# Four-layer block on eight cores: last tile in another PSUM bank, first normalisation on VectorE, late selectors, new instruction orders

## The chip, the cores and the metric

The kernel runs on all 8 cores of one Trainium2 chip. Each core takes 8 of the 64 batches (512 rows) and needs nothing from the others. The metric is device time in microseconds (us) of the slowest core. TensorE is called PE in the profile, VectorE DVE, ScalarE ACT, GpSimd POOL, and SyncE SP; SP issues all transfers.

## The reference

Four residual layers follow one another: an attention over the context, a feed-forward layer with quantised weights, a second attention with low-rank projections, and a mixture of eight experts of which two are chosen for a row. `g_xattn` and `g_ffn` are small gate vectors.

```python
x = x + jnp.tanh(g_xattn[0]) * _L0_xattn_ref(_layernorm(x, axis=-1), ctx_512, ctx_512)
x = x + jnp.tanh(g_ffn[0]) * _L0_ffn_ref(_layernorm(x, axis=-1), L0_ffn_gate_w, ...)
x = x + jnp.tanh(g_xattn[1]) * _L1_xattn_ref(_layernorm(x, axis=-1), ctx_512, L1_xattn_Wq, ...)
x = x + jnp.tanh(g_ffn[1]) * _L1_ffn_ref(_layernorm(x, axis=-1), L1_ffn_gate_w, ...)

# in the expert layer; comb holds a row's two gates, zero for the other experts
h = jax.nn.silu(jnp.einsum('td,ehd->teh', xf, w1) + b1)
y = jnp.einsum('teh,edh->ted', h, w2) + b2
out = jnp.einsum('ted,te->td', y, comb)
```

## The kernel before, in words

A core holds its 512 rows as four tiles of 128 (`t` = 0 to 3). Tile `t` uses the buffers of parity `t % 2`. All five engines have their own program, written as small functions (`a_...` first attention, `f_...` quantised feed-forward, `l_...` second attention, `e_...` experts), and `in_order` at the end of each engine's block sorts the calls by a table of numbers: `(a_trans, (11, 22, 41, 60))` puts the transposes of tile 0 to 3 at places 11, 22, 41 and 60. An engine runs its calls strictly in this order; between engines there are semaphores. So the tables alone set which tile's work lies beside which, and the four layers of different tiles overlap.

The second attention's weights are first multiplied together on the chip, in four groups of heads: `u_product`, `v_product`, `a_product`, `b_product` on PE, each emptied from bank 2 by ACT (`u_out`, `v_out`, `wa_high`, `wb_high`) and, for the last two, DVE (`wa_low`, `wb_low`). Group 2 and 3's weights are loaded into the buffers of group 0 and 1, so `head_query(2)` and `head_out(2)` on SP wait for `wb_low(0)`. `keep_warm` is 36 matmuls of zeros that fill PE while it has nothing else.

Numbers are kept in two half-precision parts: a high one by ACT, a low one by DVE or POOL (`w2_high` and `w2_low` for the experts' output weights, `l_plow` and `l_clow` on POOL for the second attention).

`bias_parts` on POOL makes three parts of the feed-forward bias. After the third (`q_bias` reaches 10) `bias_in` on SP copies them with six small transfers into `bgv`, which the first `f_prod` needs. `l_keys` on POOL multiplies `kTs` and `kT` by the rotary tables.

At the end `e_outp(0..2)` accumulates a tile's output in bank 6 for all tiles, and `e_final` on DVE adds it to the rows and lets SP write them out. `e_outp(0)` of tile `t` waits until `e_final` of tile `t-1` has emptied the bank (`e_x`).

## Time and profile before

| what | us |
|---|---|
| the two runs shown | 159.12, 160.27 |
| their median | 159.7 |
| the profiled execution, whole | 159.85 |
| its span, slowest core (core 5) | 158.0 |
| spans of the eight cores | 155.0 to 158.0 |
| busy on core 5: PE, DVE, ACT, POOL | 142.2, 113.8, 113.4, 90.6 |

Times within the trace count from the first instruction of core 5. A row of the timeline gives start, length, engine, line, operation, tile written and read, the number of instructions merged, and in brackets how long the engine stood idle before and who released it. A merged group of matmuls overlaps with the next by a little, since the ends of matmuls are modelled. "issue" is idle time for which the trace names no releaser.

### The profile page before, as it was taken

The page shows a single profiled execution, that of the slowest core. Times are in us where ns is not written, and L with a number is a line of the kernel's source. Part 1 is how long each engine was busy: PE and PEld are TensorE (multiplying, and loading weights), DVE is VectorE, ACT ScalarE, POOL GpSimd, SP SyncE. Part 2 cuts the span into 40 slices and gives each one's busy share as a digit, 9 for nine tenths or more (in the row PEclk, how much of TensorE's full clock was granted, in tenths as well). Part 3 has the DMA queues.
Part 4 walks back from the last instruction along what each step waited for, and adds up shares of the span by engine and source line. Part 5 has one row for each costly group of instructions (what it writes and reads, how often), then busy time and mean ns, then how long its engine had stood idle before and what let it go on. Part 6 is the DMA issues. An engine that isn't in the chain of part 4 may idle for free.

```text
span 158.0 us, 4446 instructions; the slowest of 8 cores (155.0 to 158.0 us)
## 1 busy us (share of the span) xinstructions
PE 142.2 (90%) x1670; PEld 105.0 (66%) x1670; DVE 113.8 (72%) x274; ACT 113.4 (72%) x218; POOL 90.6 (57%) x167
## 2 busy tenths in 40 slices
PE   2956999998899999999995799999899999999983
PEld 0233636746736757877774567778489999999972
DVE  6578788879579969989782697937967777954331
ACT  3427999998999468774674998877749989546420
POOL 6506460881457696774617247786548477485750
PEclk9999999999999999999999999999999999999999
DMA  4799999992279970000597000000000000010000
GB/s 90 148 297 350 317 247 325 249 417 87 65 184 278 266 271 7 4 0 2 177 248 306 7 0 4 4 0 4 2 4 0 0 6 4 0 39 0 33 33 33
DMA packets 6948, 17.83 MB, mean 113 GB/s; under 512 B 2000, under 2 KB 3536, under 8 KB 6160
## 3 DMA queue, kind: packets, MB, share of 16 engines
q1 hardware_dynamic: 6928, 17.56, 37.5%
q8 instruction: 13, 0.21, 0.6%
q14 instruction: 7, 0.06, 0.1%
HBM read 17.00 MB, written 0.52 MB: 111 GB/s over the span
## 4 chain that ended last, share of the span: by engine, by line
PE 66%; ACT 11%; DVE 8%; DMA 6%; issue 5%; SPq 1%; DVEq 0%
PE bank L1431 9%; PE bank L1474 9%; DMA arena<-in_w 6%; PE bank L1259 6%; PE bank L1372 5%; PE bank L1201 4%; PE bank L1064 4%; PE bank L1307 3%; PE bank L1356 3%; PE bank L1046 3%; ACT arena L809 2%; PE bank L1074 2%; ACT wgv L752 2%; PE bank L1202 2%; PE bank L1228 2%
## 5 line engine op out<-in xcount | busy, mean ns | idle before, releaser
L213 POOL TENSOR_TENSOR arena<-arena,half 128x1 f32<-128x1 f32 x16 | 10.7, 671 | 15.3 <-DVE arena L202 15.3
L1431 PE MATMUL bank<-arena,w1T 128*128 128x128 f16 x264 | 16.3, 219 | 0.0
L686 POOL TENSOR_TENSOR arena<-arena 128x512 f16<-128x512 f32 (+1 forms) x12 | 12.6, 1058 | 5.3 <-ACT arena L969 5.3
L1474 PE MATMUL bank<-w2T,arena 128*128 128x256 f16 x132 | 15.5, 272 | 0.0
L1431 PEld LDWEIGHTS bank<-arena,w1T 128*128 128x128 f16 x264 | 15.2, 98 | 0.1
L1259 PE MATMUL bank<-arena,wA 128*128 128x128 f16 x192 | 12.5, 220 | 2.4 <-issue 1.7
L1032 PE MATMUL bank<-wA 128*128 128x512 f16 x36 | 11.7, 456 | 3.1 <-DVE wA L1540 3.1
L1259 PEld LDWEIGHTS bank<-arena,wA 128*128 128x128 f16 x192 | 11.2, 98 | 3.7 <-issue 3.5
L1474 PEld LDWEIGHTS bank<-w2T,arena 128*128 128x128 f16 x132 | 12.7, 98 | 1.4
L1626 DVE TENSOR_REDUCE arena<-bank 128x8 f32<-128x512 f32 x16 | 10.7, 686 | 3.7 <-PE bank L1109 3.7
L702 POOL TENSOR_TENSOR arena<-arena 128x512 f16<-128x512 f32 x8 | 8.7, 1098 | 7.5 <-ACT arena L903 7.3
L230 ACT ACTIVATE arena<-xs,arena 128x256 f32<-128x256 f32 x16 | 9.6, 600 | 4.4 <-POOL arena L215 4.2
L694 POOL TENSOR_TENSOR arena<-arena 128x512 f16<-128x512 f32 x8 | 9.6, 1209 | 5.2 <-ACT arena L921 5.2
L957 ACT ACTIVATE arena<-bank,late 128x128 f32<-128x128 f32 x44 | 12.3, 386 | 0.3 <-PE bank L1431 0.3
L1841 DVE SCALAR_TENSOR_TENSOR arena<-arena,bank 128x512 f32<-128x512 f32 (+1 forms) x12 | 7.4, 641 | 6.4 <-PE bank L1453 6.3
L969 ACT ACTIVATE arena<-arena 128x512 f16<-128x512 f32 (+1 forms) x12 | 7.1, 624 | 6.2 <-DVE arena L1841 6.2
L1372 PE MATMUL bank<-wB,arena 128*128 128x256 f16 x96 | 11.3, 273 | 0.0
L1372 PEld LDWEIGHTS bank<-wB,arena 128*128 128x128 f16 x96 | 9.1, 98 | 1.0
L1752 DVE SCALAR_TENSOR_TENSOR arena<-bank,arena 128x512 f16<-128x512 f32 x8 | 5.5, 688 | 5.7 <-ACT arena L879 5.6
L1201 PE MATMUL bank<-wgv,arena 128*128 128x512 bf16 x32 | 9.5, 380 | 0.0
L809 ACT ACTIVATE arena<-bank 128x512 f32<-128x512 f32 x16 | 8.7, 601 | 0.2 <-PE bank L1133 0.2
L1032 PEld LDWEIGHTS bank<-wA 128*128 128x128 f16 x36 | 3.8, 112 | 7.1 <-DVE wA L1540 3.0
(206 smaller groups left out, 385.4 us busy)
## 6 DMA issues: line engine op xcount, KB each, us to landing
arena<-in_w SPq DMA_DIRECT2D x3, 1024.0 KB, 10.7
arena<-in_Wq SPq DMA_DIRECT2D x4, 512.0 KB, 9.2
arena<-in_Wo SPq DMA_DIRECT2D x4, 512.0 KB, 10.9
arena<-in_Cq SPq DMA_DIRECT2D x4, 384.0 KB, 8.9
arena<-in_w1T SPq DMA_DIRECT2D x1, 1408.0 KB, 8.4
arena<-in_w2T SPq DMA_DIRECT2D x1, 1408.0 KB, 12.8
halves<-in_halves SPq DMA_DIRECT2D x1, 1280.0 KB, 15.1
arena<-in_Dq SPq DMA_DIRECT2D x4, 192.0 KB, 8.5
```

The source lines that it names most:

```text
L213: g.tensor_tensor(ln.rs[:, p, :], ln.ve[:, p, :], half[:, :], ALU.pow).then_inc(ln.rstd, 1)
L230: a.activation(dst, src, ACT.Identity, scale=ln.rs[:, p, :], bias=ln.sh[:, p, :]).then_inc(ln.xn, 1)
L686: g.tensor_tensor(hs[:, p, 1, part], hf[:, p, part], hs[:, p, 0, part], ALU.subtract).then_inc(e_hs, 1)
L809: a.activation(PT1[:, p, j], bank[4 + j % 2][:, :], ACT.Exp, scale=8.0 ** -0.5 / (S_Q * S_K)).then_inc(a_exp, 1)
L957: last = a.activation(sh4[:, p, j * P:(j + 1) * P], bank[HID4[(p + c) % 2]][:, (j - j0) * P:(j - j0 + 1) * P], ACT.Silu, bias=b1c[:, j:j + ...
L1032: pe.matmul(bank[2][:, :], warm[:, 0:P], warm, start=True, stop=True)
L1201: pe.matmul(dst, xqT[:, p, c, :], wgv[:, c, cols], start=(c == 0), stop=False)
L1259: last = pe.matmul(bank[1][:, k * P:(k + 1) * P], wA[:, wp, c, pair * P:(pair + 1) * P], xT3[:, p, xp, c, :], start=(n == 0), stop=(n == 5))
L1372: last = pe.matmul(bank[7][:, 0:D], cT[:, p, cp, k, :], wB[:, wp, k, :], start=(k == 0 and n == 0), stop=(k == PAIRS1 - 1 and n == 2))
L1431: last = pe.matmul(bank[HID4[(p + c) % 2]][:, (j - j0) * P:(j - j0 + 1) * P], w1T[:, wp, k, j * P:(j + 1) * P], xT4[:, p, xp, k, :], start ...
L1474: last = pe.matmul(bank[6][:, 0:D], hs[:, p, hp, j * P:(j + 1) * P], w2T[:, wp, j, :], start=False, stop=(j == EB - 1 and n == 2))
L1626: v.tensor_reduce(mx1[:, p, gp, 8 * b:8 * b + 8], bank[MAX1[j % 2 if t < 2 else 0]][:, :].rearrange("p (k n) -> p k n", k=8), AX.X, ALU.ma ...
```

## The change

1. `OUT4 = [6, 6, 6, 7]`: the output of the last tile accumulates in bank 7 instead of 6. Its first `e_outp` waits for the fourth `e_cte` (bank 7 read by ACT) and no longer for `e_final` of tile 2.
2. The normalisation of tile 0 in the first layer moves from ACT to DVE (`a_normalise`); it needs the reciprocal deviation, not the shift. ACT does tiles 1 to 3.
3. The bf16 identity `idb` (32 KB) moves from the `halves` constants to the `early` ones. The waits for `halves` before `f_trans`, `f_htrans` and `e_combT` go. `halves` (1280 KB, now 1248 KB) is issued after the last group of head weights instead of after the second.
4. All five order tables are new.

```diff
-EARLY = dict(g=4, ident=P, id16=P // 2, keymask=8, rowhalf=2)
+EARLY = dict(g=4, ident=P, id16=P // 2, idb=P // 2, keymask=8, rowhalf=2)
-HALVES = dict(idb=P, sel1=PAIRS1 * P, ...)
+HALVES = dict(sel1=PAIRS1 * P, ...)
+        OUT4 = [6, 6, 6, 7]
...
-        def normalise(a, ln, read):
-            def f(t, p):
+        def normalise(a, ln, read, first=0):
+            def f(n, p):
+                t = n + first
+                p = t % 2
+                if first and n == 0:
+                    a.wait_ge(ln.xn, ln.base + first)
...
+            def a_normalise():
+                v.wait_ge(ln1.rstd, 1)
+                dst = ln1.out[:, 0, :].rearrange("n (g k i) -> n k g i", k=8, g=4)
+                src = xs[:, 0, :].rearrange("n (k g i) -> n k g i", k=8, g=4)
+                v.tensor_scalar(dst, src, ln1.mv[:, 0, 0:1], ln1.rs[:, 0, :], ALU.subtract, ALU.mult).then_inc(ln1.xn, 1)
...
                     pe.wait_ge(e_hs, 3 * t + c + 1)
-                    if t and c == 0:
+                    if c == 0 and 0 < t < TILES - 1:
                         pe.wait_ge(e_x, t)
+                    elif c == 0 and t:
+                        pe.wait_ge(e_cte, TILES)
...
-                        pe.matmul(bank[6][:, 0:D], cT16[0:3 * GATES, p], ...
+                        pe.matmul(bank[OUT4[t]][:, 0:D], cT16[0:3 * GATES, p], ...
...
SP:
-                (head_query, (10, 13, 18, 22)),
-                (head_out, (11, 14, 20, 23)),
+                (head_query, (10, 13, 15, 22)),
+                (head_out, (11, 14, 20, 21)),
-                (halves_in, (15,)),
+                (halves_in, (23,)),
POOL:
-                (zero_corners, (0, 11)),
+                (zero_corners, (6, 7)),
-                (bias_parts, (16, 18, 22)),
+                (bias_parts, (22, 23, 26)),
DVE:
-                (w2_low, (182, 187)),
+                (w2_low, (148, 153)),
```

What the tables move, at three places.

PE, where the four weight products of head group 1 end and the feed-forward layer begins. `L1150` (`L1155` in the changed kernel) is `a_weighted`, `L1074` (`L1079`) is `b_product`, `L1201` (`L1205`) is `f_prod`. Before:

```order
L1133 MATMUL bank<-arena 128x256 x4
L1150 MATMUL bank<-arena 32x4x64 x4
L1074 MATMUL bank<-arena 64x256 x4
L1150 MATMUL bank<-arena 32x4x64 x4
L1201 MATMUL bank<-wgv,arena 128x512 x2
```

In the changed kernel:

```order
L1138 MATMUL bank<-arena 128x256 x4
L1155 MATMUL bank<-arena 32x4x64 x8
L1079 MATMUL bank<-arena 64x256 x4
L1205 MATMUL bank<-wgv,arena 128x512 x2
L1206 MATMUL bank<-bgv,arena 128x512
```

`b_product(1)` stood between the two halves of `a_weighted` of tile 3; now it stands behind both.

SP, from the constants to the third and fourth group of head weights. Before:

```order
L446 DMA halves<-in_halves 128x5120
L430 DMA tables<-in_tables 128x256
L452 DMA bgv<-bpart 1x16x128 x6
L414 DMA arena<-in_Dq 96x512
L415 DMA arena<-in_Cq 96x1024
L417 DMA arena<-in_ET 64x2x64 x2
L438 DMA kTs<-in_kTs 128x512
L424 DMA arena<-in_Wq 128x1024
```

In the changed kernel:

```order
L419 DMA arena<-in_Dq 96x512
L420 DMA arena<-in_Cq 96x1024
L422 DMA arena<-in_ET 64x2x64 x2
L435 DMA tables<-in_tables 128x256
L457 DMA bgv<-bpart 1x16x128 x6
L439 DMA kT<-in_kT 128x512
L443 DMA kTs<-in_kTs 128x512
L429 DMA arena<-in_Wq 128x1024
```

The first three of these belong to group 2 and wait for `wb_low(0)`; they and the tables now stand ahead of the six bias transfers.

PE, the last rows. `L1453` (`L1454`) is `e_spread`, `L1471` and `L1474` (`L1474` and `L1477`) are `e_outp`. Before:

```order
L1453 MATMUL bank<-arena,halves 128x128 x4
L1474 MATMUL bank<-w2T,arena 128x256 x9
L1453 MATMUL bank<-arena,halves 128x128 x3
L1471 MATMUL bank<-b2s,arena 128x256
L1474 MATMUL bank<-w2T,arena 128x256 x33
```

In the changed kernel:

```order
L1454 MATMUL bank<-arena,halves 128x128 x8
L1474 MATMUL bank<-b2s,arena 128x256
L1477 MATMUL bank<-w2T,arena 128x256 x33
L1454 MATMUL bank<-arena,halves 128x128 x3
L1474 MATMUL bank<-b2s,arena 128x256
L1477 MATMUL bank<-w2T,arena 128x256 x33
```

The 34 matmuls of tile 2 now run in one piece; the last three spreads still stand directly ahead of tile 3's.

## Rows read from the trace of the kernel before

**Rows 1.** The page: span, busy time and share of each engine.

```profile
span 158.0 us, 4446 instructions; the slowest of 8 cores (155.0 to 158.0 us)
...
PE 142.2 (90%) x1670; PEld 105.0 (66%) x1670; DVE 113.8 (72%) x274; ACT 113.4 (72%) x218; POOL 90.6 (57%) x167
```

**Rows 2.** Stages: length, busy us of PE, PEld, DVE, ACT, POOL, PE clock, DMA.

```profile
25.60:47.00 21.40, 19.57 (x192) 13.24 (x193) 16.75 (x41) 20.33 (x32) 11.15 (x28) 1.00 0.70 202
...
84.00:108.00 24.00, 20.99 (x359) 15.12 (x357) 14.62 (x24) 18.69 (x33) 15.10 (x17) 1.00 0.11 41
```

**Rows 3.** Timeline of PE, the tail.

```profile
150.66 0.33 PE L1453 MATMUL bank<-arena,halves 128*128 128x128 bf16 x3
151.50 0.27 PE L1471 MATMUL bank<-b2s,arena 96*128 96x256 bf16 x1 [0.50 <-DVE xs L1848]
```

**Rows 4.** Timeline of PE, waits between 72 and 115 us.

```profile
74.90 0.42 PE L1277 MATMUL bank<-kbd,arena 128*64 128x128 f16 x8 [0.20 <-DVE wB L1589]
...
85.81 0.34 PE L1259 MATMUL bank<-arena,wA 128*128 128x128 f16 x3 [1.67 <-issue]
...
87.84 0.42 PE L1277 MATMUL bank<-kbd,arena 128*64 128x128 f16 x8 [0.69 <-ACT arena L879]
88.66 1.54 PE L1259 MATMUL bank<-arena,wA 128*128 128x128 f16 x24 [0.39 <-DVE arena L1752]
...
92.31 0.84 PE L1307 MATMUL bank<-arena,kbd 128*128 128x512 f16 x3 [0.26 <-ACT arena L898]
...
112.47 0.82 PE L1356 MATMUL bank<-arena,vbd 128*128 128x512 f16 x3 [0.36 <-DVE arena L1785]
...
114.22 0.81 PE L1356 MATMUL bank<-arena,vbd 128*128 128x512 f16 x3 [0.26 <-issue]
```

**Rows 5.** Timeline, first 16 us: first transpose on PE; one normalisation, tanh on ACT.

```profile
9.31 0.62 PE L1093 MATMUL bank<-early,arena 128*128 128x128 f16 x8 [1.39 <-DMA early<-in_early]
...
10.89 0.20 ACT L741 ACTIVATE gT<-early 128x4 f32<-128x4 f32 x1
...
15.60 0.59 ACT L230 ACTIVATE arena<-xs,arena 128x256 f32<-128x256 f32 x1
```

**Rows 6.** Timeline of PE around the end of head group 1.

```profile
45.25 1.08 PE L1074 MATMUL bank<-arena 128*64 128x256 f32 x8 [0.34 <-DVE wA L1583]
46.26 0.69 PE L1150 MATMUL bank<-arena 128*32 128x256 f32 x8
46.88 0.61 PE L1201 MATMUL bank<-wgv,arena 128*128 128x512 bf16 x2
```

**Rows 7.** Timeline: ACT and PE at the weight products of group 2.

```profile
51.30 0.39 ACT L765 ACTIVATE arena<-bank 128x256 f32<-128x256 f32 x1
...
52.69 0.61 PE L1054 MATMUL bank<-arena 128*128 128x128 f32 x4
```

**Rows 8.** Timeline of DVE and POOL near 100 us.

```profile
99.44 1.62 DVE L1853 SCALAR_TENSOR_TENSOR w1T<-arena,w1T 128x1408 f16<-128x1408 f32 x1
...
99.96 2.05 POOL L694 TENSOR_TENSOR arena<-arena 128x512 f16<-128x512 f32 x1 [1.32 <-ACT arena L921]
...
101.97 1.09 POOL L702 TENSOR_TENSOR arena<-arena 128x512 f16<-128x512 f32 x1
```

**Rows 9.** Timeline: wb_low(0) on DVE, transfers on SP, first key product on POOL.

```profile
35.24 0.69 DVE L1589 SCALAR_TENSOR_TENSOR wB<-bank,wB 128x512 f16<-128x512 f32 x1 [0.38 <-ACT wB L780]
...
36.38 4.67 SPq L452 DMA_DIRECT2D bgv<-bpart  x6
...
41.16 0.49 SPq L414 DMA_DIRECT2D arena<-in_Dq  x1
...
43.56 0.58 SPq L438 DMA_DIRECT2D kTs<-in_kTs  x1
...
50.95 1.26 POOL L631 TENSOR_TENSOR arena<-kTs,tables 128x512 f32<-128x512 f32 x1
```

**Rows 10.** Transfers: operation, KB each, median us from issue to landing.

```profile
bgv<-bpart SPq DMA_DIRECT2D x6, 4.0 KB, 1.7
```

More of the change, by code:

```diff
@@ L104, in build @@
         id16 = early[:, early_at["id16"]].bitcast(F16)
+        idb = early[:, early_at["idb"]].bitcast(BF16)
         keymask = early[:, early_at["keymask"]].bitcast(F16).rearrange("p (c k) -> p c k", c=4)
@@ L111, in build @@
         bgvf = late[0:16, late_at["bgv"]]
-        idb = halves[:, halves_at["idb"]].bitcast(BF16)
         sel1 = halves[:, halves_at["sel1"]].bitcast(BF16).rearrange("p (a b) -> p a b", a=PAIRS1)
@@ L468, in _ @@
             in_order(
[L469 to L470 removed]
+                (rows_in, (0, 1, 2)),
+                (keys_in, (3, 6)),
                 (early_in, (4,)),
@@ new lines, in _ @@
+                (a_exps(3), (14, 21, 34, 45)),
+                (a_oevac, (18, 28, 40, 47)),
+                (gates, (20,)),
+                (u_out, (22, 35, 53, 65)),
+                (ternary_out, (23, 25, 36)),
+                (v_out, (24, 37, 54, 66)),
+                (wa_high, (26, 43, 55, 70)),
+                (wb_high, (30, 48, 60, 79)),
+                (normalise(a, ln2, f_tr), (33, 39, 52, 61)),
+                (f_xevac, (46, 51, 58, 69)),
+                (f_silu(0), (49, 56, 62, 72)),
@@ new lines, in _ @@
+                (a_weighted(1), (51, 70, 89, 101)),
+                (a_weighted(2), (54, 75, 90, 102)),
+                (a_weighted(3), (56, 76, 91, 103)),
+                (scale_sums, (61,)),
+                (u_product, (65, 85, 111, 126)),
+                (a_outT, (68, 82, 96, 106)),
+                (v_product, (69, 88, 113, 128)),
+                (a_product, (72, 93, 115, 131)),
+                (b_product, (79, 104, 120, 141)),
+                (f_trans, (97, 109, 116, 130)),
+                (f_prod(0, 0), (105, 112, 122, 134)),
@@ new lines, in _ @@
+                (f_prod(1, 0), (107, 117, 121, 132)),
+                (f_prod(0, 1), (108, 114, 124, 135)),
+                (f_prod(1, 1), (110, 118, 127, 136)),
+                (f_htrans, (119, 125, 137, 143)),
+                (f_outp, (123, 129, 139, 147)),
+                (l_trans, (133, 140, 148, 161)),
+                (l_query(0), (138, 145, 154, 165)),
+                (l_query(1), (142, 151, 159, 173)),
+                (l_pass1(0), (144, 150, 157, 168)),
+                (l_pass1(1), (146, 153, 163, 177)),
@@ L1536, in _ @@
+                (e_outp(1), (224, 235, 243, 247)),
+                (e_outp(2), (225, 236, 244, 248)))
         @block.vector
@@ new lines, in _ @@
+                (wb_low, (50, 69, 86, 112)),
+                (f_xmax, (57, 61, 77, 87)),
+                (f_xclip, (58, 62, 78, 88)),
+                (f_xscale, (59, 63, 79, 89)),
+                (f_xround, (60, 68, 80, 95)),
+                (f_value(0), (75, 83, 94, 105)),
+                (f_value(1), (76, 84, 97, 106)),
+                (f_hscale, (81, 85, 98, 107)),
+                (f_final, (90, 99, 110, 122)),
+                (sums3, (91, 100, 111, 126)),
+                (moments3, (92, 101, 113, 129)),
@@ new lines, in _ @@
+                (l_zero, (93,)),
+                (variance3, (96, 102, 115, 130)),
+                (l_tlow, (103, 109, 123, 136)),
+                (l_qlow(0), (108, 120, 131, 142)),
+                (l_keys_low, (114, 117)),
+                (l_qlow(1), (116, 125, 135, 152)),
+                (l_max(0), (118, 121, 132, 143)),
+                (l_max(1), (119, 127, 137, 150)),
+                (l_values_low, (124, 128)),
+                (w1_low, (133, 140)),
+                (l_rsum(0), (134, 144, 154, 163)),
@@ L1929, in packed @@
+                (e_route, (172, 179, 191, 195)),
+                (b2_rows, (183,)),
+                (e_scale(0), (185, 189, 196, 200)),
+                (e_scale(1), (187, 190, 197, 201)),
+                (e_scale(2), (188, 193, 199, 203)),
+                (e_final, (194, 198, 202, 204)))
 def packed(sizes, parts, dtype):
```

325 lines of the change are left out of this document (129 added, 196 removed).

## The prediction

> **What bounds the kernel now.** I read the busy shares first, then the stages, then the timeline of PE. PE is busy for 142.2 of 158.0 us, the next engines for some 114 [rows 1]. The stages say where that matters. From 25.6 to 47 us ACT has 20.33 us of work in 21.4, PE 19.57: ACT sets the pace there, and PE waits for it in small pieces. From 84 to 108 us PE is busy 20.99 of 24 and no other engine is near its limit [rows 2]: PE is the bound with holes in it. So an order can only gain by closing holes in PE, or in the early part by taking work off ACT; whatever only shifts work between engines that wait anyway gives nothing.
>
> The holes after 72 us are few. Seven of them stand in [rows 4], and one in the tail: PE ended its last spread at 150.66 + 0.33 = 150.99 and started the last tile's output at 151.50, held by `e_final` [rows 3]. The 1.67 us in [rows 4] has no releaser and lies inside one piece of 24 matmuls that contains no wait; no order in the tables addresses it, so I leave it in. All sums are against the profiled execution, 159.85 us whole with a span of 158.0; the median of the runs shown, 159.7, is 0.15 lower, and I take that off at the end.
>
> **Part by part.**
>
> *Bank 7 for the last tile.* It removes 151.50 - 150.99 = 0.5 us [rows 3], and PE has nothing else to wait for: by the new rows tile 3's first two chunks are spread long before. The third chunk's scaling stands on DVE behind `e_final` of tile 2 as it did; it is needed only after 25 of 34 matmuls of a piece that follows, so it stays hidden. **-0.5.** Bounds: 0 if that chunk became late, -0.5.
>
> *Reordered PE in the second attention.* The hole of 0.20 ahead of `l_pass1` goes, since the eight transposes of `f_htrans` now stand between. The 0.39 at 88.66 is largely covered, because a score piece stands between `l_pass1` and `l_query`. The 0.26 at 92.31 now has a whole query piece ahead of it. The 0.36 and 0.26 at 112.47 and 114.22 are where `l_weighted` waits for the context product; one of the expert pieces of 1.4 us now lies between. The 0.69 at 87.84 stays: the rows around it are the same in both orders. Sum of the five: 0.20 + 0.39 + 0.26 + 0.36 + 0.26 = 1.47 [rows 4]. I take **-1.2**, since the score piece waits itself for an exponential. Bounds: 0 and -1.5.
>
> *First normalisation on DVE.* ACT loses one of 0.59 us, the tanh of 0.20, which was done at 10.89 while ACT waited for the first weights, moves into the busy stretch [rows 5]: -0.4. What DVE gains in work lies before the first transpose, which waits for `early` at 9.31 with 1.39 us to spare [rows 5]. `early` itself is 32 KB longer, by the 202 GB/s of [rows 2] 0.2 us (an estimate), and everything behind it comes that much later; half of it hides. **-0.3.** Bounds: -0.6 and +0.4.
>
> *`b_product(1)` behind all of `a_weighted`.* In before, PE did this 1.08 us piece at 45.25 while the last exponentials of tile 3 were under way, and had 0.34 us of waiting; the second half of `a_weighted` followed at 46.26 and `f_prod` at 46.88 [rows 6]. Now PE has nothing for that gap and the piece comes after it. ACT's evacuation of the feed-forward input stands behind the exponentials, which brings these forward by about 0.6. **+0.6.** Bounds: 0 and +1.1, the whole piece.
>
> *`v_product(2)` one `f_prod` earlier.* PE reached it at 52.69, ACT had emptied bank 2 at 51.30 + 0.39 = 51.69, so it had 1.0 us in hand [rows 7]. One `f_prod` (two matmuls and a bias one, 0.65 us by the steps of the timeline) less between them, and ACT's normalisation of 0.59 ahead of that evacuation: the slack is gone. **+0.3.** Bounds: 0 and +1.1.
>
> *`w2_low` some forty calls earlier,* now beside the second attention instead of the experts. It is a DVE operation on two tensors in memory, as `w1_low` is. [Rows 8] show what that does: while it ran from 99.44 to 101.06, POOL's subtraction, which otherwise takes 1.09, took 2.05. Two such operations, each up to 0.96 us on POOL, whose low parts the sums and `l_weighted` wait for. POOL has 24 - 15.1 us free in that stage [rows 2], so most is hidden. **+0.3.** Bounds: 0 and +1.9. The Trainium skill, SBUF — State Buffer, section "SBUF: two separate sides", says that DVE and GpSimd share one pair of ports as an exclusive lock, which a DVE operation with two SBUF inputs takes for the whole instruction against a GpSimd one that reads SBUF; by that rule alone the sum would have the full +1.9 here, and by the row above, taken with POOL's free time, less.
>
> *`halves` late, `idb` early.* The three waits for `halves` never held PE, so removing them is worth nothing. The load has some 25 us until its first use above 80 us. **0.** What it does for others is to free the queue; no engine waited for a transfer between 25 us and the end in this core, so nothing comes back. Were it late, the first scores would wait: not likely.
>
> *SP's new order.* Before, the six bias transfers started at 36.38 and took 4.67 us of issue; group 2's first three, from 41.16 to 43.56, came behind [rows 9]. Now those 2.4 us and the tables (about 0.9) come first, and they wait for `wb_low(0)`, which ended at 35.24 + 0.69 = 35.93 and which I expect 1 us later, since DVE's long rounding stands ahead of it. So the bias starts at 37.0 + 2.4 + 0.9 = 40.3, its issue ends at 45.0, and with 1.7 us to landing [rows 10] from the start of the sixth (44.2) it is there at 45.9 to 46.7. `f_prod` wants it at 46.88 [rows 6]. **0**, but only just.
>
> Sum: -0.5 - 1.2 - 0.3 + 0.6 + 0.3 + 0.3 = -0.8; 159.85 - 0.8 = 159.05, less 0.15: **158.9 us**.
>
> **The rivals.**
>
> *The SP chain becomes late (slower).* The place is `f_prod(0,0)` of tile 0 and, behind it, POOL. If `wb_low(0)` ends after 37.5 us, each further us lands the bias later than PE wants it. And `kTs` is issued behind the bias: at 43.56 before, now at 45.5 or later. POOL's product with it, 1.26 us at 50.95 before [rows 9], now stands directly ahead of the deviation of tile 2 for the second norm; ACT's normalisation waits for that, `u_out` stands behind it, PE's `v_product(2)` behind that. With `wb_low(0)` 1 us beyond the margin: +1.0 at `f_prod`, +1.1 at `v_product(2)`, so 158.9 + 2.1 = **161.0**. For it speaks that the margin is 0.2 us; against it that my 1 us for `wb_low(0)` is already the late end. Chance 0.15.
>
> *`w2_low` holds POOL, and PE waits (slower).* Both operations block a subtraction that the next piece of PE needs: 1.9 instead of 0.3, so **160.5**. For it: the doubled row in [rows 8]. Against: PE did not wait at that place before. Chance 0.10.
>
> *Only the tail.* The new orders close holes and open as many; bank 7 is what is left: 159.85 - 0.5 - 0.15 = **159.2**. It is also what would be seen if the orders do nothing. Holes of this size come and go with any reordering, which speaks for it; against it that four of the five have an evident cover. Chance 0.18.
>
> *The early stretch gains too.* All seven holes but the 1.67 close (0.20 + 0.69 + 0.39 + 0.26 + 0.36 + 0.26 = 2.2), the tail gives 0.5, ACT 0.6, and nothing new is opened: -3.3, so 159.7 - 3.3 = **156.4**. Against it: ACT has 95% work in the early stage [rows 2], so no order speeds that up. Chance 0.12.
>
> My forecast has 0.45, with 157.9 to 159.9 as its own spread from the bounds above.
>
> **How the numbers follow.** The likeliest time is 158.9. A range from 156.8 to 161.0 leaves out most of the last rival and what lies beyond the first, together under 0.2. A measurement of this kernel can tell about 2% from no change, which is 3.2 us: under 156.5 is faster, over 162.9 slower. Faster needs the last rival in full: 0.09, and 0.01 for what I have not thought of: 0.10. Slower needs both slow rivals at once or worse: 0.05. The rest, 0.85, is within 2%.
>
> **What would show it.** PE's last `e_outp` should start within 0.1 us of the last spread's end. Between 70 and 115 us the sum of PE's waits (without "issue" inside a piece) should fall from 2.2 to about 1. Around 46 us PE should show one wait of 0.5 to 1 us for the exponentials ahead of the last `a_weighted`. If the first `f_prod` waits for `bgv`, or `v_product(2)` for an ACT that waits for POOL behind `kTs`, the first rival is at work. If a POOL subtraction of 2 us beside `w2_low` is followed by a PE wait, it is the second. The forecast is wrong in kind if PE's first weight product starts more than 1 us earlier or later than it did, since I let the early part give only 0.3.

## The result

The changed kernel took 163.01 us (median of 11 executions, 161.77 to 165.81), the kernel before, next to it, 160.11 (10 executions, 159.12 to 162.67). The ratio is 1.0186 with a 95% interval of 1.0137 to 1.0235: slower by some 3 us, where 158.9 had been forecast, and outside the range of 156.8 to 161.0. The interval lies wholly above 1; whether the loss is more or less than 2% it leaves open.

The page of the changed kernel, slowest core of its profiled execution (164.11 us whole): the span, PE's busy time, the granted clock in 40 slices, and the shares of the chain of waits.

```profile
span 162.3 us, 4443 instructions; the slowest of 8 cores (155.9 to 162.3 us)
...
PE 147.2 (91%) x1667; PEld 107.4 (66%) x1670; DVE 115.0 (71%) x275; ACT 112.9 (70%) x217; POOL 90.9 (56%) x167
...
PEclk9999999999999999999998579999999999999999
...
PE 57%; DVE 15%; DMA 8%; ACT 7%; issue 7%; POOL 2%; SPq 2%; DVEq 0%; ACTq 0%; POOLq 0%
```

Against [rows 1] PE is busy 5 us longer with the same work. The clock row shows the larger part of why: three slices below full speed. The mean clock of 0.979 is 3.4 us of the span; the six cores at full clock are busy for 142.8 to 145.3 us, where the cores of before had 141.6 to 143.6. Four of the eight cores:

```profile
core 1: 155.9 us, clock 1.000
core 2: 157.9 us, clock 0.999
core 3: 159.2 us, clock 1.000
core 4: 162.3 us, clock 0.979
```

Core 1, which has no irregular wait in either kernel, is only 0.9 us slower than it was (155.0). The time is that of the slowest core, so the comparison needs all cores of all executions. I use two numbers for each kernel: the **mean span** of a core and the **mean slowest** core of an execution, the profiled executions included. The ratios use undisturbed executions alone, the two means all but three in which cores of one die took over 168 us (one each of before_late_w, alw_attn_old and alw_sp_query3).

| kernel | executions | ratio to before (95%) | mean span | mean slowest | cores with clock under 0.995 |
|---|---|---|---|---|---|
| before | 84 | 1 | 156.3 | 158.6 | 19% |
| after | 13 | 1.0186 (1.0137 to 1.0235) | 158.8 | 161.8 | 18% |
| before_late_w | 9 | 0.9954 (0.9909 to 0.9999) | 155.7 | 157.6 | 14% |
| after_late_w | 10 | 1.0076 (1.0023 to 1.0128) | 158.1 | 160.7 | 14% |
| second_new | 4 | 1.0115 (1.0003 to 1.0226) | 157.7 | 160.2 | 22% |
| first_new | 4 | 1.0129 (1.0046 to 1.0213) | 158.7 | 160.1 | 9% |
| best1 | 12 | 0.9922 (0.9871 to 0.9973) | 155.5 | 157.3 | 17% |
| second_lw | 12 | 0.9994 (0.9955 to 1.0033) | 156.3 | 158.1 | 17% |
| alw_norm_act | 6 | 1.0177 (1.0073 to 1.028) | 158.6 | 161.9 | 19% |
| alw_attn_old | 7 | 0.9953 (0.9912 to 0.9994) | 156.6 | 157.6 | 5% |
| alw_bprod | 12 | 1.0079 (1.0025 to 1.0134) | 158.1 | 160.2 | 10% |
| alw_pool_keys | 12 | 1.0124 (1.0072 to 1.0176) | 158.2 | 160.7 | 23% |
| alw_sp_query3 | 5 | 1.0271 (1.0226 to 1.0316) | 160.2 | 163.6 | 55% |
| alw_pool_wo | 6 | 1.0232 (1.0174 to 1.0289) | 160.6 | 162.8 | 75% |
| alw_sp_old | 6 | 1.0449 (1.0387 to 1.051) | 162.9 | 165.0 | 88% |
| best1_w2early | 12 | 1.0047 (1.0006 to 1.0088) | 158.1 | 159.3 | 5% |
| best2 | 6 | 0.9874 (0.9814 to 0.9935) | 155.7 | 157.1 | 23% |

The spread between executions puts 0.1 to 0.3 us on a mean span; the four groups of executions of before gave 156.2, 156.4, 156.3 and 156.5. The mean slowest core is looser: the same four groups gave 158.1, 159.0, 158.3 and 159.0, so differences of less than 1 us in that column are not shown by it alone.

### The profile page after: what moved, and what is told of

Its sections match the earlier page's. It is cut to its first block, busy times and chain, and to the rows that moved or that the text cites. A ratio compares the mean times of both kernels' runs of the same rounds, so it can differ in the third digit from the quotient of the medians.

```text
span 162.3 us, 4443 instructions; the slowest of 8 cores (155.9 to 162.3 us)
## 1 busy us (share of the span) xinstructions
PE 147.2 (91%) x1667; PEld 107.4 (66%) x1670; DVE 115.0 (71%) x275; ACT 112.9 (70%) x217; POOL 90.9 (56%) x167
## 4 chain that ended last, share of the span: by engine, by line
PE 57%; DVE 15%; DMA 8%; ACT 7%; issue 7%; POOL 2%; SPq 2%; DVEq 0%; ACTq 0%; POOLq 0%
PE bank L1432 9%; PE bank L1477 9%; PE bank L1375 7%; DMA arena<-in_ET 6%; PE bank L1037 5%; DVE arena L1636 4%; PE bank L1262 3%; PE bank L1310 3%; PE bank L1359 3%; PE bank L1069 2%; PE bank L1155 2%; DVE arena L1570 2%; DMA xs<-in_x 2%; PE bank L1454 2%; ACT arena L814 1%
## 5 line engine op out<-in xcount | busy, mean ns | idle before, releaser
L707 POOL TENSOR_TENSOR arena<-arena 128x512 f16<-128x512 f32 x8 | 9.6, 1202 | 13.4 <-ACT arena L908 13.4
L1262 PE MATMUL bank<-arena,wA 128*128 128x128 f16 x192 | 13.3, 228 | 3.2 <-issue 2.1
L1477 PE MATMUL bank<-w2T,arena 128*128 128x256 f16 x132 | 15.4, 272 | 0.0
L1262 PEld LDWEIGHTS bank<-arena,wA 128*128 128x128 f16 x192 | 12.2, 103 | 4.6 <-issue 4.0
L691 POOL TENSOR_TENSOR arena<-arena 128x512 f16<-128x512 f32 (+1 forms) x12 | 12.0, 1017 | 5.0 <-ACT arena L974 5.0
L213 POOL TENSOR_TENSOR arena<-arena,half 128x1 f32<-128x1 f32 x16 | 10.0, 624 | 8.6 <-DVE arena L202 8.6
L1477 PEld LDWEIGHTS bank<-w2T,arena 128*128 128x128 f16 x132 | 12.8, 98 | 1.4
L699 POOL TENSOR_TENSOR arena<-arena 128x512 f16<-128x512 f32 x8 | 9.9, 1238 | 6.9 <-ACT arena L926 6.7
L234 ACT ACTIVATE arena<-xs,arena 128x256 f32<-128x256 f32 x15 | 9.0, 601 | 1.2 <-POOL arena L215 1.2
L1205 PE MATMUL bank<-wgv,arena 128*128 128x512 bf16 x29 | 8.9, 380 | 0.4 <-issue 0.3
```

The source lines that it names most:

```text
L213: g.tensor_tensor(ln.rs[:, p, :], ln.ve[:, p, :], half[:, :], ALU.pow).then_inc(ln.rstd, 1)
L691: g.tensor_tensor(hs[:, p, 1, part], hf[:, p, part], hs[:, p, 0, part], ALU.subtract).then_inc(e_hs, 1)
L699: g.tensor_tensor(cT[:, p, 1, :, half_b], cf[:, b].rearrange("p (k n) -> p k n", k=8), cT[:, p, 0, :, half_b], ALU.subtract).then_inc(l_cl, 1)
L707: g.tensor_tensor(PT3[:, p, 1, b], PTf[:, b], PT3[:, p, 0, b], ALU.subtract).then_inc(l_pl, 1)
L1262: last = pe.matmul(bank[1][:, k * P:(k + 1) * P], wA[:, wp, c, pair * P:(pair + 1) * P], xT3[:, p, xp, c, :], start=(n == 0), stop=(n == 5))
L1477: last = pe.matmul(bank[OUT4[t]][:, 0:D], hs[:, p, hp, j * P:(j + 1) * P], w2T[:, wp, j, :], start=False, stop=(j == EB - 1 and n == 2))
```

## The experiments

### The wait inside the piece of 24 matmuls

The prediction left the 1.67 us of [rows 4] in, as something that no order addresses. In the changed kernel four cores have such a wait, and on the two with the longest the clock falls behind it. Timeline of PE on core 4, then the stages there (length, busy us of PE, PEld, DVE, ACT, POOL, granted clock, DMA share, GB/s):

```profile
84.47 1.37 PE L1262 MATMUL bank<-arena,wA 128*128 128x128 f16 x21 [0.39 <-DVE arena L1762]
87.97 0.33 PE L1262 MATMUL bank<-arena,wA 128*128 128x128 f16 x3 [2.13 <-issue]
...
93.17 2.39 PE L1262 MATMUL bank<-arena,wA 128*128 128x128 f16 x24
```

```profile
86.00:88.00 2.00, 0.03 (x1) 0.03 (x1) 0.33 (x2) 0.17 (x1) 1.65 (x3) 1.00 0.76 315
88.00:90.00 2.00, 2.00 (x15) 1.11 (x14) 0.00 (x0) 0.27 (x1) 0.22 (x1) 0.55 0.04 17
...
92.00:94.00 2.00, 2.00 (x19) 1.45 (x18) 1.07 (x2) 2.00 (x3) 1.09 (x1) 0.50 0.03 8
```

The granted clock is 0.50, the lower level of 1.2 GHz, and the 24 matmuls take 2.39 us instead of 1.54. From its last `f_outp` to `l_sums` of tile 1 core 4 loses 4.8 us on core 1: 2.1 by the wait and 2.7 behind it, where the clock is low. On core 6 it is 4.2, of which 1.6 are the wait.

The view of the transfers has a queue of kind "instruction" (13 packets of 16 KB for PE's program). The packet that should come near 76 us came 4.9 to 8.4 us after `w1T` was issued on the cores of before, and the two cores with a wait are those where it took 7.5 or more. The other three kernels with early weights (after, and second_new and first_new below) agree: over all 32 cores the nine with a wait had it 7.6 to 9.5 us after the issue, the 23 others 0.9 to 6.9. The Trainium skill, Runtime: NRT & Kernel Launch, section "Instruction fetch mechanics", says that an engine's instructions come in 16 KiB blocks over a transfer queue of its own, and that this is mostly hidden. The trace agrees with the size and shows a case that isn't hidden. Two kernels issue the expert weights (2.8 MB) later; the last lines are in `w1_high` and `w2_high`:

```diff
                 sp.wait_ge(m_bl, GROUPS)
+                sp.wait_ge(l_mx, 1)
...
-                    sp.dma_start(w2f, d["w2T"]).then_inc(ld_w1, 16)
+                    sp.dma_start(w2f, d["w2T"]).then_inc(ld_kT, 16)
...
-                    a.wait_ge(ld_w1, 32)
+                    a.wait_ge(ld_w1, 16)
...
+                if c == 0:
+                    a.wait_ge(ld_kT, 32)
```

> The kernel before, with one change: the two transfers of the expert weights (w1T, w2T, 2.8 MB) also wait for the first row maximum of the second attention, which puts their issue about 2.7 us later (core 1 of before: issue at 73.6, first maximum done at 76.3), and the two have a semaphore each. Theory 'instruction blocks': in before, the engine's own instruction packets (queue q8, 16 KB each) came at 79.5 on core 1, 4.9 to 8.4 us after the issue of w1T on the eight cores, and the unexplained wait of PE inside a piece of 24 matmuls was there just where that distance was 7.5 or more (0.77 us on core 2, 1.67 on core 5). With the weights issued later the packet comes before them: no wait of PE called issue between 80 and 92 us on any core, packet near 75 us, slowest core's span about 157 instead of 158, ratio 0.993 (0.988 to 0.998). Rival 'no matter of the transfer': the wait stays on one or two cores, ratio 1.00, or above it if the first rounding of w1T on ScalarE (85.8 on core 1) is now late.

> The changed kernel with the same delay of the expert weights (issue at 74.6 on core 1, first maximum done at 77.4, so 2.8 us later). Theory 'instruction blocks': four cores of the changed kernel had the wait (0.49, 1.32, 1.58, 2.13 us), and on the two with the longest ones the granted clock was lower for some 8 us afterwards, together 4.3 to 4.9 us behind core 1; without it the slowest core is one that waits for head transfers, near 159 to 160 span: ratio to before 1.004 (0.998 to 1.010) instead of 1.0186, and no core with a mean clock under 0.995. Rival 'the orders alone': the ratio stays at 1.015 to 1.02.

The transfers of core 5: in before from 83 to 84 us, between the packets of the weights; in before_late_w from 76 to 78, ahead of them.

```profile
q1 hardware_dynamic: 22, 0.25, 69.3%
q8 instruction: 1, 0.02, 7.6%
```

```profile
q8 instruction: 1, 0.02, 2.9%
```

The packet came at 75.8 to 77.2 on all eight cores of before_late_w, and the wait is gone. All thirteen kernels with late weights confirm it: not one of their 104 cores has this wait, while 9 of 32 had it with the weights early (before 2, after 4, second_new 3, first_new 0). That the weights' transfers cause this wait is shown. But it doesn't explain the slowdown: the delay takes 0.6 us off the mean span of before and 0.7 off that of after, and 1.0 and 1.1 off the slowest. By these numbers both kernels carry about the same burden, and two cores against four in one profile of each doesn't tell them apart. The ratios alone (1.0186 to 1.0076, and 1 to 0.9954) would give the changed kernel the larger share; their intervals are wide enough for both.

### First stage or second

These two take each engine's order from one kernel up to the third normalisation and from the other behind it.

> The kernel before up to the feed-forward stage, and from the third normalisation on (second attention, experts, tail) the changed orders of PE, ScalarE, VectorE and GpSimd, with the last tile's output in bank 7. Theory 'the second stage loses': in the traces the waits of PE in the second attention rose from 2.4 (0.20, 0.25, 0.69, 0.39, 0.36, 0.26, 0.26) to 3.2 us on core 1, the tail gives 0.5 back: ratio 1.000 to 1.006. Rival, my recorded terms (-1.2 for the holes, -0.5 for the tail, +0.3 for w2_low): -1.4 us, ratio 0.991.

> The changed kernel up to the feed-forward stage (its transfer order, bf16 identity early, late selectors, normalisation on VectorE, its orders), and from the third normalisation on the orders of before, with all outputs in bank 6. Theory 'the first stage loses': on core 1, free of every irregular wait, the first f_prod starts 1.2 us later than in before and the third u_product 1.5 later, and on the other cores the head group transfers add 0.3 to 2 us more: ratio 1.010 (1.005 to 1.016). Rival, my recorded terms (-0.3, +0.6, +0.3, 0, 0): +0.6 us, ratio 1.004, with no wait of PE for Wo or ET beyond what before shows.

Both lose, first_new most: +2.4 us on the mean span. second_new, +1.4, contains a fault of mine: on five cores PE waits 1.1 us at the first row sums. The trace names no releaser; GpSimd split the second bias ahead of the probabilities there, and with that put back the wait is gone (second_lw). So the second stage was tried again without it, with late weights, beside the tail alone:

```diff
+        OUT4 = [6, 6, 6, 7]
```

> The kernel before with two changes: the expert weights issued after the first row maximum, with a semaphore each (as in before_late_w, 0.9954), and the last tile's output in bank 7. My recorded term for the tail was -0.5 us (PE's last output starts when the last spread ends, no wait of 0.50 for VectorE). Theory 'the tail term holds': a further 0.003 below before_late_w, so 0.992 (0.988 to 0.996), mean span of a core 155.2 instead of 155.7. Rival: what bank 7 frees is lost in the last VectorE operation, ratio 0.995.

> The kernel before up to the feed-forward stage, the changed orders from the third normalisation on, bank 7 for the last tile, and the expert weights issued late. GpSimd's splitting of the second bias stands behind the first two probability subtractions, as in before, since in second_new it held these and cost PE 1.1 us at the first row sums on five cores. Against best1 this shows what the orders of the second attention do by themselves. Theory 'no gain': PE's waits there rise by 0.8 us and what leaves the path gives that back: +0.2 to +0.4 us over best1, ratio 0.994. My recorded terms (-1.2 and +0.3): -0.9 us from best1, ratio 0.987.

best1 against before_late_w: -0.2 us mean, -0.3 slowest, the latter within its spread. Its tail on core 1, and that of the changed kernel on core 4:

```profile
147.50 0.33 PE L1457 MATMUL bank<-arena,halves 128*128 128x128 bf16 x3
147.66 0.27 PE L1477 MATMUL bank<-b2s,arena 96*128 96x256 bf16 x1
147.78 4.08 PE L1480 MATMUL bank<-w2T,arena 128*128 128x256 f16 x33
```

```profile
155.61 0.33 PE L1454 MATMUL bank<-arena,halves 128*128 128x128 bf16 x3
155.78 0.27 PE L1474 MATMUL bank<-b2s,arena 96*128 96x256 bf16 x1
155.89 3.77 PE L1477 MATMUL bank<-w2T,arena 128*128 128x256 f16 x33
```

The wait of 0.50 in [rows 3] is gone in both. In best1 0.3 of it comes back inside the last piece, whose 33 matmuls take 4.08 us instead of 3.77, as one step of 0.41 where all others take 0.11: it stands where the second chunk begins, whose low part GpSimd finished just then (149.3 us). In the changed kernel tile 2's output is one piece, GpSimd is done in time, and the step isn't there. second_lw against best1 is +0.8 on the mean and on the slowest, and from the last `f_outp` to the last spread core 1 needs 71.6 us instead of 70.8. So the orders of the second attention cost 0.8 where the terms had -0.9. On core 1 of the changed kernel (waits between 73 and 113 us; left out is one of 0.16 without a releaser):

```profile
76.06 1.54 PE L1262 MATMUL bank<-arena,wA 128*128 128x128 f16 x24 [0.70 <-DVE arena L1762]
...
82.81 1.54 PE L1262 MATMUL bank<-arena,wA 128*128 128x128 f16 x24 [0.39 <-DVE arena L1762]
...
86.04 0.42 PE L1280 MATMUL bank<-kbd,arena 128*64 128x128 f16 x8 [0.69 <-ACT arena L884]
86.62 0.82 PE L1310 MATMUL bank<-arena,kbd 128*128 128x512 f16 x3 [0.16 <-ACT arena L903]
...
93.97 0.42 PE L1280 MATMUL bank<-kbd,arena 128*64 128x128 f16 x8 [0.41 <-ACT arena L884]
...
100.30 0.42 PE L1280 MATMUL bank<-kbd,arena 128*64 128x128 f16 x8 [0.28 <-ACT arena L884]
...
111.75 0.82 PE L1359 MATMUL bank<-arena,vbd 128*128 128x512 f16 x3 [0.37 <-DVE arena L1795]
```

Put side by side piece for piece, four of the five holes that the prediction closed are closed. The 0.20 is covered by the eight transposes. The 0.39 ahead of `l_query(1)` of tile 2 is gone, since the score piece `L1310` stands ahead of it; that piece waits 0.16 itself. The two of 0.26 are gone. Only the 0.36 is still there (0.37). But five waits are new or longer. The query piece behind the transposes waits 0.70 for VectorE, where it waited for nothing. The one at 82.81 waits 0.39, where before has 0.25 (an eighth hole, at 82.77 on core 5, which the prediction left out). `l_pass1` of tile 3 waits 0.41 and 0.28 for ScalarE, and there is the 0.16.

### w2 beside the second attention

```diff
-                (w2_high, (116, 133)),
-                (w2_low, (182, 187)),
+                (w2_high, (106, 114)),
+                (w2_low, (148, 152)),
```

> best1 (before with late expert weights and bank 7; ratio 0.9922, mean span of a core 155.5), and of the changed orders only this: ScalarE's roundings of w2T and VectorE's w2_low stand beside the second attention, at the neighbours that they have in the changed kernel, not beside the experts. My recorded term was +0.3 us (bounds 0 and +1.9, the upper one by GpSimd's two subtractions that take 2.05 instead of 1.09 us, which is also what a lock on the shared port would make of it). Theory 'as recorded': mean span 155.8. Theory 'the whole of the second attention's loss': the orders of this stage cost 0.8 together (156.3 against 155.5), and the four long operations of w2 are all of it: 156.3. Rival 'lock': 157.4.

It cost 2.65 us of mean span. Core 1: two operations of VectorE, one row of GpSimd, and PE.

```profile
99.72 2.30 DVE L1865 SCALAR_TENSOR_TENSOR w2T<-arena,w2T 128x1536 f16<-128x1536 f32 x1
101.94 0.68 DVE L1744 TENSOR_REDUCE arena<-bank 128x8 f32<-128x512 f32 x1
...
99.31 3.65 POOL L704 TENSOR_TENSOR arena<-arena 128x512 f16<-128x512 f32 x2
...
102.67 0.28 PE L1295 MATMUL bank<-early,arena 128*16 128x128 f32 x1 [1.72 <-DVE arena L1744]
```

PE waits 1.72 us (1.72 or 1.73 on all eight cores) for a row maximum that stands behind `w2_low` on VectorE itself, and 0.63 at the output projection without a named releaser. GpSimd's two subtractions take 3.65 instead of twice 1.09, one of them 2.60, as in [rows 8], and `w2_low` takes 2.30 where it took 1.75 with the experts; but PE's long wait names VectorE. The rows overlap: `w2_low`, begun at 99.72, is 0.55 longer while GpSimd's first subtraction runs to 100.39, and the second one, begun at 100.36, is 1.5 longer while `w2_low` runs to 102.02. The rule of the shared port (the Trainium skill, SBUF — State Buffer, "SBUF: two separate sides") says that one of the two holds it for its whole instruction, and the trace agrees with both rows. So 0.55 of PE's 1.72 may come by that way, and the rest by the place in VectorE's own order. This price belongs to the orders of before. In the changed kernel and in second_lw `w2_low` also stands beside the second attention (98.00 us on core 1 of the changed kernel), but takes 1.75, and PE waits at no row maximum. So the 2.65 can't be taken as a part of the 0.8 that the orders of this stage cost together; what `w2_low` costs among the changed orders was not tried by itself.

### Parts of the first stage

All of these start from after_late_w.

```diff
# alw_norm_act
-                (normalise(a, ln1, a_qh, 1), (1, 3, 5)),      # and a_normalise on DVE
+                (normalise(a, ln1, a_qh), (0, 2, 4, 6)),
# alw_bprod, PE:  a_weighted(0), (1), b_product(1), a_weighted(2), (3) of tile 3
# alw_attn_old:   PE, ScalarE, VectorE, GpSimd in the order of before up to the first f_trans
```

> The changed kernel with late expert weights, and the first normalisation back on ScalarE as its first instruction of that kind; all other orders stay. My recorded term for the move was -0.3 us, so without it +0.3: mean span of a core 158.4, ratio 1.0095. Theory 'the move costs': in the traces the first transpose of the queries on core 1 starts 0.4 us later and the second attention-score stage 0.9 us later with it, so undoing it gives -0.5: mean span 157.6, ratio 1.0045.

> The changed kernel with late expert weights, and b_product(1) moved back to between the two halves of the last a_weighted on PE, as in before. My recorded term was +0.6 for the move (bounds 0 and +1.1); the first f_prod stands 1.2 us after its place in before on core 1 while the first f_trans stands 0.9 after. Theory 'as recorded': mean span of a core 0.4 to 0.6 lower, 157.6. Rival 'the exponentials are forward already': the hole no longer waits, and the piece costs the same on either side, 158.1.

> The changed kernel with late expert weights; up to the first transpose of the feed-forward stage the four engines go through their work in the order of before, with the first normalisation on ScalarE; the transfer order and everything behind stay as changed. The first f_trans of after and after_late_w starts at 43.5 us on the mean of eight cores, in kernels with the old order at 42.8. Theory 'the first attention loses': it comes back to 42.8 and the mean span of a core falls by 0.7 (158.1 to 157.4), ratio about 1.003. Rival 'the transfers set it' (the earlier constants are 32 KB longer, rows and keys come in another order): f_trans stays at 43.5 and the span at 158.1. My recorded term for this stage was -0.3, by which undoing it would add 0.3.

Without the normalisation's move the mean span is 158.6 instead of 158.1, but the executions of before next to these were 0.3 slower as well (156.4 and 156.2), so 0.2 to 0.5 us in the forecast's direction, not clear of the spread of six executions. `b_product(1)` is worth nothing: 158.1 either way. The old order of the first attention gives 1.5 of the 2.4 us that after_late_w lies above before_late_w on the mean span, and all of the 3.1 us on the slowest core (160.7, 157.6 and 157.6, each within 0.5). Cores with a lowered clock are 14% and 5% (11 of 80, 3 of 56), too few to call that a difference, as before itself has 19%. The place that I had named for it is not: the first `f_trans` came at 43.4, not at 42.8, with a hole of 0.7 ahead of it at the seam of the two orders. Which of the moves in this stage costs the time is not settled. Behind the stage the profiles say more. Mean start over all cores: seven kernels with the old first stage (before, before_late_w, best1, best2, second_lw, second_new, best1_w2early), five with the new one and the changed transfers (after, after_late_w, first_new, alw_bprod, alw_norm_act), and alw_attn_old:

| us | old, 56 cores | new, 40 cores | alw_attn_old, 8 cores |
|---|---|---|---|
| first `b_product` | 32.1 | 34.5 | 31.7 |
| end of `wb_low(0)` | 35.3 | 36.9 | 34.9 |
| first `f_trans` | 42.8 | 43.5 | 43.4 |
| first `f_prod` | 46.4 | 47.4 | 46.8 |
| first `l_trans` | 67.2 | 69.0 | 67.2 |
| last `f_outp` | 77.7 | 80.0 | 78.3 |

The loss grows in three steps: 1.0 by the first `f_prod`, 0.8 from there to the first `l_trans`, 0.5 to the last `f_outp`. In PE's new order more stands ahead of the first `b_product`; it starts 2.4 us later and delays `wb_low(0)`, although the first `f_trans` comes only 0.7 later. The waits that follow lie in the second step. alw_attn_old removes that one whole and half of the first, and leaves the third.

It shows at 53 us. `head_out(2)` sends the output weights of group 2, the last transfer of SP's series for that group; `a_product(2)` on PE waits for them. SP and PE in before (core 5), in the changed kernel (core 2), and in alw_attn_old (core 2):

```profile
45.12 0.56 SPq L426 DMA_DIRECT2D arena<-in_Wo  x1
...
53.78 1.99 PE L1064 MATMUL bank<-arena 128*128 128x64 f32 x16
```

```profile
46.35 0.43 SPq L431 DMA_DIRECT2D arena<-in_Wo  x1
...
54.60 1.97 PE L1069 MATMUL bank<-arena 128*128 128x64 f32 x16 [1.04 <-DMA arena<-in_Wo]
```

```profile
43.69 0.43 SPq L431 DMA_DIRECT2D arena<-in_Wo  x1
...
53.30 1.99 PE L1072 MATMUL bank<-arena 128*128 128x64 f32 x16
```

Mean issue over eight cores: 45.2 in before, 46.4 in after, 46.6 in after_late_w, 44.7 in alw_attn_old. PE wants the weights 8.5 to 8.9 us after that in before (6.7 on core 3) and 7.2 to 7.9 in the changed kernel, and the transfer took 7 to 10 us. So some cores of after wait up to 1.63 us, others not at all: a small delay of all cores decides how many of eight wait, and the time is that of the worst. The old orders aren't free of it: of the 56 cores of the table 9 wait at the third `a_product`, 0.3 to 1.0 us, though their lead was 8.6 to 9.2; of the 40 with the new ones 21 do, 0.2 to 2.1; of alw_attn_old's 8 none, though five of them wait 0.2 to 0.7 at `v_product(2)` for ScalarE.

Two things hold the series back. It starts when `wb_low(0)` is done, at 36.3 to 37.6 in the two kernels and at 34.5 to 35.9 in alw_attn_old. And the bias transfers in its middle wait for the third bias part on GpSimd, which the new table puts some 4 us later. GpSimd in before (core 5), GpSimd and SP in the changed kernel (core 2):

```profile
36.07 0.28 POOL L522 CAST bpart<-late 16x128 bf16<-16x128 f32 x1
```

```profile
39.91 0.28 POOL L527 CAST bpart<-late 16x128 bf16<-16x128 f32 x1
...
40.22 4.05 SPq L457 DMA_DIRECT2D bgv<-bpart  x6
```

On three of eight cores of the changed kernel (2, 3 and 6) SP stood 0.5 us for that part; on the other five the two came within 0.3 us of each other. In alw_attn_old the part is done at 34.9 to 36.2 and doesn't hold SP.

The first rival is in the same place. Core 3 of the changed kernel: GpSimd, ScalarE, PE.

```profile
50.76 1.27 POOL L636 TENSOR_TENSOR arena<-kTs,tables 128x512 f32<-128x512 f32 x1 [5.93 <-DMA kTs<-in_kTs]
...
53.01 0.60 ACT L234 ACTIVATE arena<-xs,arena 128x256 f32<-128x256 f32 x1 [1.50 <-POOL arena L215]
...
53.94 0.71 PE L1059 MATMUL bank<-arena 128*128 128x128 f32 x4 [1.20 <-ACT arena L770]
```

Three kernels move one thing each there, and a fourth puts all transfers back:

```diff
# alw_pool_keys, POOL
-                (rstd(g, ln2), (20, 27, 31, 36)),
-                (l_keys, (32, 30, 35)),
+                (rstd(g, ln2), (20, 27, 30, 36)),
+                (l_keys, (32, 31, 35)),
# alw_sp_query3, SP:  head_query(3) ahead of head_out(3)
# alw_pool_wo:        alw_pool_keys, and on SP head_out(2) ahead of kT and kTs
# alw_sp_old:         every transfer in the order of before
```

> The changed kernel with late expert weights, and one swap on GpSimd: the product with the swapped keys (1.27 us, which waits for the transfer of kTs) stands behind the deviation of tile 2 for the second norm, not ahead of it. Theory 'my first rival is at work': the wait of PE at v_product(2) for ScalarE (1.2, 0.6, 0.6, 0.6 us on four of eight cores of after_late_w, 0.6, 1.2, 0.5 on three of after) is gone on all cores, mean span 0.3 to 0.5 lower, and the tail of the spread (the highest tenth at 161.0) comes down by about 1. Rival: the evacuation behind the normalisation is late anyway, and nothing changes.

> The changed kernel with late expert weights, and one swap on SyncE: the query transfers of head group 3 go out ahead of its output weights, as in before, some 1.4 us earlier. Theory 'a transfer is late': the wait of PE at u_product(3) for in_ET (0.3, 0.4, 0.6, 0.4, 0.7 us on five cores of after, 1.1 and 0.3 on two of after_late_w) is gone, mean span of a core 0.2 to 0.3 lower; the waits for in_Wo at a_product(2) (0.2 to 0.9) stay, since group 2 is as it was. Rival: the wait moves to a_product(3), whose output weights are later now, and nothing is gained.

> The changed kernel with late expert weights, the kTs product on GpSimd behind the deviation of tile 2 (as in alw_pool_keys), and the output weights of head group 2 issued ahead of kT and kTs, 1.2 us earlier. In alw_pool_keys PE waited for in_Wo at a_product(2) on six of eight cores: 1.8, 1.9, 2.0, 1.6 and 0.3, 0.2 us, and the four long waits were followed by a lower granted clock. Theory 'late output weights': the waits shrink by about 1.2 each, the share of cores with a mean clock under 0.995 falls from 23% to near 10%, mean span from 158.15 to 157.4. Rival 'transfers share the same bandwidth': the order of issue matters little, 158.1.

> The changed kernel with late expert weights (after_late_w, 1.0076, mean span of a core 158.1), and all of SyncE's transfers in the order of before: the six bias transfers ahead of group 2, the query transfers of group 3 ahead of its output weights, the selectors at their old place. Theory 'head transfers': the waits of PE for ET (0.3 to 1.1 us) and for ScalarE behind the swapped keys (0.6 to 1.2) go, those for Wo (0.2 to 0.9) shrink: mean span of a core down by 0.8 to 1.2, ratio 1.001. Rival 'orders of the engines alone': mean span within 0.2 of 158.1, ratio 1.007.

All four expectations missed in size, the last three also in sign, and they say the same. alw_pool_keys removed the wait at `v_product(2)` on every core, as expected, and gained nothing, since the output weights were next: PE reached `a_product(2)` earlier and waited there.

```profile
47.30 0.43 SPq L431 DMA_DIRECT2D arena<-in_Wo  x1
...
55.25 2.41 PE L1072 MATMUL bank<-arena 128*128 128x64 f32 x16 [1.79 <-DMA arena<-in_Wo]
```

alw_sp_query3 put 0.8 MB more beside these weights, and they came later still (core 4):

```profile
47.08 0.43 SPq L431 DMA_DIRECT2D arena<-in_Wo  x1
...
57.19 2.42 PE L1072 MATMUL bank<-arena 128*128 128x64 f32 x16 [3.58 <-DMA arena<-in_Wo]
```

alw_pool_wo did bring them in time (a wait of 0.24 on core 0), and delayed `kTs`, behind which GpSimd's parts for the next `f_trans` stand:

```profile
55.21 1.26 POOL L637 TENSOR_TENSOR arena<-kTs,tables 128x512 f32<-128x512 f32 x1 [4.08 <-DMA kTs<-in_kTs]
...
58.98 0.37 PE L1185 MATMUL bank<-early,arena 128*128 128x128 f16 x2 [3.15 <-issue]
```

alw_sp_old, where GpSimd reaches `kTs` far ahead of its transfer, shows the rival's full price and the clock behind it (`a_product(2)` 3.51 instead of 1.99). It isn't a plain test of SP's order, though: with the bias first, all of group 2 stands behind the third bias part, and its first transfer goes out at 44.5 on the mean, where before has 40.8. Its core 0:

```profile
40.48 0.28 POOL L528 CAST bpart<-late 16x128 bf16<-16x128 f32 x1
40.79 3.76 SPq L457 DMA_DIRECT2D bgv<-bpart  x6
...
53.12 1.26 POOL L637 TENSOR_TENSOR arena<-kTs,tables 128x512 f32<-128x512 f32 x1 [7.98 <-DMA kTs<-in_kTs]
...
56.28 1.22 PE L1062 MATMUL bank<-arena 128*128 128x128 f32 x4 [3.25 <-ACT arena L771]
...
58.58 3.51 PE L1072 MATMUL bank<-arena 128*128 128x64 f32 x16
```

So SP's order isn't bad by itself (alw_attn_old has the new one and no wait for weights), nor is the old one good by itself: it fits a bias part that is ready at 36 us, and the change had moved that to 40. In each of these four kernels a transfer that was brought forward made another one late. Which of the two, `wb_low(0)` or the bias part, is the dearer was not tried.

### Late selectors on the best kernel

> best1, and of the changed kernel's transfers only this: the bf16 identity lies in the early constants, and the selectors (1.25 MB) go out behind the last head group instead of behind the second. My recorded term for it was 0. Theory 'it frees the early queue': in before the selectors travelled from 22 to 40 us together with the second half of groups 0 and 1, and PE waited for in_Wo at a_product(0) on cores 0 and 3 (1.4, 1.1) and again in best1 (1.7 us on core 2); these waits shrink, mean span of a core 155.5 to 155.1, ratio 0.990. Theory 'as recorded': 155.5, 0.992. Rival: the selectors now travel with group 3, whose ET is late by 0.3 to 0.7 us on some cores: 155.8, 0.994.

best2 has the mean span of best1 (155.7 and 155.5) and a slowest core lower by 0.15. Its ratio of 0.9874 is the lowest; it overlaps best1's. The recorded 0 stands. It is 1.3% faster than before (0.7 to 1.9) and, by the two ratios, 3% faster than the changed kernel.

## Why the prediction was wrong

1. **Bank 7, -0.5: right in the changed kernel.** PE starts the last output with the last spread, and from the start of the last spread to the end core 1 needs 6.7 us instead of 7.4. With the old orders around it (best1) 0.3 comes back as a wait for GpSimd's part of the second chunk, and the mean span shows 0.2.
2. **Holes of the second attention, -1.2, and `w2_low`, +0.3: wrong, +0.8 together.** PE's waits from 70 to 115 us on core 1 rose from 2.4 to 3.2 us, where the text asked for about 1. Four of the five holes closed as forecast, 0.20 + 0.39 + 0.26 + 0.26 = 1.1, near the 1.2 taken. What failed is that the term had nothing for holes that the same moves open: 0.70, 0.41, 0.28 and 0.16 twice, and 0.25 that became 0.39, together 1.85. I looked only at the places that had a hole, and didn't ask of the pieces that moved up when their producer is ready. For `w2_low` I took GpSimd as the place of the cost; among the old orders it is what stands behind `w2_low` on VectorE (1.7 us of PE), among the changed ones PE doesn't wait there.
3. **First normalisation, -0.3: not refuted** (0.2 to 0.5 in its direction, within the spread).
4. **`b_product(1)`, +0.6: wrong, 0.** The predicted wait of 0.5 to 1 us at the exponentials isn't in the trace.
5. **`v_product(2)`, +0.3: right on average** (0.55, 1.20, 0.50 us on three cores of eight, none on five), and worth nothing alone, since the next transfer is late too.
6. **Halves late, 0: nothing else is seen** (155.7 and 155.5).
7. **The transfers behind `wb_low(0)`, 0: one of the two steps that failed.** The bias was forecast to start at 40.3 and started at 39.8 to 41.1, and no `f_prod` is shown waiting for it. That number is partly luck: the sum added SP's transfers and left out the third bias part on GpSimd, which was done at 39.7 to 40.8 and was the later of the two on three cores. And the sum stopped at the bias. Behind it stand `kT`, `kTs` and group 2's `in_Wq`, `in_Ckv` and `in_Wo`, the last 1.2 us later than before, and its lead fell from some 8.7 to 7.2 to 7.9 us. SP's order alone is not at fault, as alw_attn_old shows.
8. **What no term held, and the other step that failed: the first attention's order,** 1.5 us on the mean and 3.1 on the slowest core. I had costed single moves in it, and left the rest at nothing because ACT is the bound there. PE's first `b_product` came 2.4 us later, and the transfers of group 2 hang on what follows it. The sign that was to show the forecast wrong in kind, PE's first weight product more than 1 us off, stood ahead of this: it came at 25.8 us on the mean, 25.7 before.

On the slowest core after_late_w lies 3.1 us above before_late_w: -0.3 for the tail, +0.8 for the second attention, +3.1 for the first, and -0.5 left over. The last is only what makes the sum come out, and each of the others is known to about 0.5. How the first attention's 3.1 us divide among its moves, the waits and the clock stays open.

The reason behind point 7 is in one sentence of the prediction: "no engine waited for a transfer between 25 us and the end in this core". It was true of core 5. On cores 0 and 3 of the same profile PE waited 1.39 and 1.11 us for `in_Wo` at the first `a_product`. The metric is the slowest of eight cores, and the profile that I read was of one. The first rival named the mechanism that is seen on cores 0, 3 and 6. It wasn't the forecast, and its 161.0 was too low: half of it was a wait at `f_prod` that no trace shows, and it had neither the wait for `in_Wo` nor the holes of point 2.

## What to carry to other kernels

Where the time is that of the slowest core, read the waits of all cores: one that shows on two of eight in a profile can decide most executions. For each transfer work out the lead (issue to first use) against its slowest landing; where the lead is within the spread of the landing, a delay too small to show on one core decides the slowest of eight. When a piece moves up, ask when its producer is ready, not only whether the old hole has a cover; and a long operation is to be priced first by what is queued behind it on its own engine.

## What the hardware showed

- The packets of PE's program stand between those of the data. With 2.8 MB issued shortly ahead of one of them, PE stood still for 0.5 to 2.2 us on 9 of 32 cores; with the weights issued some 2.7 us later, on none of 104.
- A wait of PE can cost twice. After 2.13 and 1.58 us (cores 4 and 6 of after) the granted clock went to 1.2 GHz for some 6 to 7 us and took another 2.6 to 2.7; after 1.32, 1.63 and 1.67 us (core 7 of after twice, core 5 of before) it did not. Two cores of second_new waited 1.88 us at the same place: on core 0 the clock fell, on core 2 it stayed. So the length of the wait alone doesn't tell.
- Six bias transfers of 4 KB keep SP for 3.7 to 5.0 us, differently on each core. That spread alone is larger than the lead that the output weights lost.
